# The last tile of a two-layer recurrent block: gate layer before soma layer, the modulation row earlier, beta added in channel layout

### What is the reference?

```python
def block(x):
    y = x + einsum('bnh,boh->bno', x, W) + b          # subject layer
    ctx = causal_ema(y, tau_ctx)
    wg = sigmoid(concat([y, ctx]) @ Wg.T + bg)         # gate layer
    h1 = gelu(y @ Wn1.T + bn1)                         # hidden
    mod = 0.5 + sigmoid(h1 @ Wn2.T + bn2)              # modulation, 2 values per position
    traces = [causal_ema(y * wg * mod[..., d], tau[d]) for d in range(2)]
    temporal = sum(softmax(blend, 0)[d] * traces[d] for d in range(2))
    gate = sigmoid(temporal @ Wtemp.T + btemp)         # temporal layer
    soma = gelu(y @ Wsoma.T + bsoma)                   # soma layer
    out = (soma * gate) @ Wout.T                       # output layer
    return y + layernorm(out) * gamma + beta
```

### Which lines change?

All of it is in tile 7, the last one, and at the end of tile 6.

- TensorE no longer does tile 7's soma layer at the end of tile 6. It starts tile 7 with the gate layer, in psB (banks 1, 3, 0, 2), follows with the soma layer in psA, then the temporal layer in psB again.
- ScalarE's activations of tile 7 are reordered to match, soma chunks between the blended traces.
- ScalarE adds beta to y in channel layout (into xraw) at the end of tile 6. The two transpositions of tile 7 read xraw and both lie inside the traces; GpSimd's addition of beta is left out for tile 7.
- VectorE finishes the modulation row inside tile 6's norm, and SyncE sends it ahead of tile 6's stores.
- The output layer of tile 7 does all four row tiles of chunk 1 before the low parts are complete, as other tiles do.
- Tile 6 leaves the hardware loop of tiles 4 to 6 and is written out on its own; 4 columns are added to a small constant.

```diff
--- before
+++ after
...
 CTX_ORDER = (2, 3, 0, 1)
+LAST_BANK = (1, 3, 0, 2)
...
 V_BG, V_BSOMA, V_BTEMP, V_BN1, V_BLEND = 0, 4, 8, 12, 13
-V_COLS = 21
+V_BETA = V_BLEND + 8
+V_COLS = 25
...
...
                 spread_mod(n + 1)
                 residual(n + 1)
+            spread_mod(7)
             store(6)
-            spread_mod(7)
             residual(7)
...
...
                             m.then_inc(t_mm, 1)
-            def output_layer(n, early):
+            def last_gate_layer(n):
+                for o in range(KT):
+                    if o == 0:
+                        pe.wait_ge(y_hi, n * KT + KT)
+                    if o == 2:
+                        pe.wait_ge(h1_hi, n + 1)
+                    if o == 3:
+                        pe.wait_ge(mod_th, n + 1)
+                    bank = psB[:, LAST_BANK[o]]
+                    for k in range(KT):
+                        split_mm(bank, cols(wg, k, o), pair(ys, k), k == 0, False)
+                    for i, k in enumerate(CTX_ORDER):
+                        if o == 0:
+                            pe.wait_ge(ctx_lo, n * KT + i + 1)
+                        m = split_mm(bank, cols(wg, KT + k, o), pair(cts, k), False, i == KT - 1)
+                    m.then_inc(g_mm, 1)
+            def last_soma_layer(n):
+                pe.wait_ge(ln_centred, n * KT)
+                for o in range(KT):
+                    for k in range(KT):
+                        m = split_mm(psA[:, o], cols(wsoma, k, o), pair(ys, k), k == 0, k == KT - 1)
+                    m.then_inc(s_mm, 1)
+            def last_temporal_layer(n):
+                for k in range(KT):
+                    pe.wait_ge(bl_lo, n * KT + k + 1)
+                    for o in range(KT):
+                        if k == 0:
+                            pe.wait_ge(g_th, n * KT + o + 1)
+                        m = split_mm(psB[:, LAST_BANK[o]], cols(wtemp, k, o), pair(cts, tr_slot(k)),
+                                     k == 0, k == KT - 1)
+                        if k == KT - 1:
+                            m.then_inc(t_mm, 1)
+            def output_layer(n, early, last=False):
...
...
                     for j in row_tiles:
                         if k == 0:
-                            need(pe, t_th, n * KT + j + 1)
+                            need(pe, soma_done if last else t_th, n * KT + j + 1)
                         with_high(k, j)
...
...
                     m.then_inc(o_mm, 1)
-            def step(n, first=False, last=False, boundary=False):
+            def step(n, first=False, boundary=False, before_last=False):
                 gate_layer(n, first)
                 if boundary:
                     pe.wait_ge(w1_lo, KT)
-                if not last:
-                    subject_layer(n + 1)
+                subject_layer(n + 1)
                 temporal_layer(n, first)
-                if not last:
-                    hidden(n + 1)
+                hidden(n + 1)
                 if first:
                     weights(END)
-                output_layer(n, early=(range(KT), range(2) if last else range(KT)))
-                if not last:
-                    modulation(n + 1)
+                output_layer(n, early=(range(KT), range(KT)))
+                modulation(n + 1)
+                if not before_last:
                     soma_layer(n + 1)
+            def last_step(n):
+                last_gate_layer(n)
+                last_soma_layer(n)
+                last_temporal_layer(n)
+                output_layer(n, early=(range(KT), range(KT)), last=True)
...
...
                     act.activation(y[:, o], psB[:, o], ACT.Identity, bias=bsubj[:, b, o:o + 1])
                     act.activation(ys[:, o, HI], psB[:, o], ACT.Identity, bias=bsubj[:, b, o:o + 1]).then_inc(y_hi, 1)
+            def residual_with_beta(n):
+                act.wait_ge(y_hi, n * KT + KT)
+                act.wait_ge(xl, n * KT + KT)
+                for o in range(KT):
+                    act.activation(xraw[:, o], y[:, o], ACT.Identity, bias=vec[:, V_BETA + o:V_BETA + o + 1])\
+                       .then_inc(yb_done, 1)
...
...
                 split_blend(n, KT - 1)
-            def temporal_gates(n):
+            def last_gates(n):
+                def gate(o):
+                    act.wait_ge(g_mm, n * KT + o + 1)
+                    if o >= 2:
+                        act.wait_ge(blended, n * KT + o - 1)
+                    act.activation(th[:, o % 2], psB[:, LAST_BANK[o]], ACT.Tanh, bias=half_b[:, V_BG + o:V_BG + o + 1],
+                                   scale=0.5).then_inc(g_th, 1)
+                def soma_chunk(o):
+                    act.wait_ge(s_mm, n * KT + o + 1)
+                    act.activation(soma[:, o], psA[:, o], ACT.Gelu, bias=vec[:, V_BSOMA + o:V_BSOMA + o + 1])\
+                       .then_inc(soma_done, 1)
+                act.wait_ge(sg_lo, n * KT)
+                gate(0)
+                gate(1)
+                split_blend(n, 0)
+                gate(2)
+                split_blend(n, 1)
+                gate(3)
+                act.wait_ge(sg_raw, n * KT)
+                soma_chunk(0)
+                split_blend(n, 2)
+                soma_chunk(1)
+                soma_chunk(2)
+                soma_chunk(3)
+                split_blend(n, 3)
+            def temporal_gates(n, last=False):
                 def gate(i):
...
                     else:
                         need(act, res_in, (n + 1) * RES_DMAS * 16)
-                    act.activation(gate_slots[i], psA[:, i], ACT.Tanh,
+                    act.activation(gate_slots[i], psB[:, LAST_BANK[i]] if last else psA[:, i], ACT.Tanh,
                                    bias=half_b[:, V_BTEMP + i:V_BTEMP + i + 1], scale=0.5).then_inc(t_th, 1)
...
...
                 high(3)
-            def step(n, b_next, last=False, boundary=False):
+            def step(n, b_next, boundary=False, before_last=False):
                 if boundary:
...
...
                     gates(n, late_x=n + 1)
                 else:
-                    if not last:
-                        split_x(n + 1)
+                    split_x(n + 1)
                     gates(n)
-                if not last:
-                    make_y(n + 1, b_next)
-                    split_ctx(n + 1, (0, 1))
+                make_y(n + 1, b_next)
+                split_ctx(n + 1, (0, 1))
                 temporal_gates(n)
-                if not last:
-                    hidden(n + 1)
-                    split_ctx(n + 1, (2, 3))
-                    modulation(n + 1)
+                hidden(n + 1)
+                split_ctx(n + 1, (2, 3))
+                modulation(n + 1)
+                if before_last:
+                    residual_with_beta(n + 1)
+                else:
                     soma_act(n + 1)
+            def last_step(n):
+                last_gates(n)
+                temporal_gates(n, last=True)
...
             step(0)
-            with pool.Fori(1, TILES) as n:
+            with pool.Fori(1, TILES - 1) as n:
                 step(n)
+            inv_std(TILES - 1)
...
...
                 minus(cts[:, tr_slot(c), LO], tr0[:, c % 2], cts[:, tr_slot(c), HI]).then_inc(bl_lo, 1)
-            def turn(n, i):
+            def turn(n, i, source=y):
...
                     need(dve, res_in, n * RES_DMAS * 16 + i * QUADS * 16)
                 for j in range(PAIR):
-                    rows_j = y[:, :, (i * PAIR + j) * P:(i * PAIR + j + 1) * P]
+                    rows_j = source[:, :, (i * PAIR + j) * P:(i * PAIR + j + 1) * P]
                     dve.transpose(turning[:, :, j].rearrange("p b (k f) -> p b k f", k=KT),
                                   rows_j.rearrange("p k (t b) -> p b k t", b=P // QP)).then_inc(turned, 1)
-            def traces(n, boundary=False):
+            def traces(n, boundary=False, last=False):
                 STEPS = 6
...
...
                     if boundary and c == 1:
                         x_low(n + 1)
-                    if c == 1:
+                    if c == 1 and not last:
                         turn(n, 1)
+                    if last and c == 0:
+                        dve.wait_ge(yb_done, KT)
+                        turn(n, 0, xraw)
+                    if last and c == 1:
+                        turn(n, 1, xraw)
                 blend_low(n, KT - 1)
...
...
                 def finish(j):
                     need(dve, ln_centred, n * KT + j + 1)
-                    need(dve, res_beta, n * KT + j + 1)
+                    if last:
+                        dve.wait_ge(res_in, (n + 1) * RES_DMAS * 16)
+                    else:
+                        need(dve, res_beta, n * KT + j + 1)
                     need(dve, ln_rstd, n * KT + j + 1)
...
...
                     if j == 2:
                         finish(0)
+                if before_last:
+                    modulation(n + 1)
                 need(dve, ln_stats, n * KT + KT)
...
...
                 link(dve.memset(ctx_last[:], 0.0))
```

(42 more changed lines are left out.)

### Where does the old version spend its time?

How to read it: one execution, slowest core, us unless ns; L and a number is a source line. 1 busy time by engine, 2 the same in 40 slices (tenths; PEclk the granted TensorE clock), 3 DMA queues, 4 the chain that set the end, 5 groups by cost and what they waited for, 6 DMA issues and landing times.

```text
span 583.2 us, 7063 instructions
## 1 busy us (share of the span) xinstructions
PE 561.4 (96%) x2452; PEld 460.4 (79%) x2452; DVE 494.3 (85%) x744; ACT 205.9 (35%) x342; POOL 80.9 (14%) x108
## 2 busy tenths in 40 slices
PE   8989978999999999999999999999999999999975
PEld 7768847888888888888878888888888888888853
DVE  4999999599995999869996899959999599984986
ACT  4763144311633144233452314432263324421130
POOL 0400040100410021200302004010042002120042
PEclk9999998999999999999999999999999999999999
DMA  7473300213002230141102130021300220022101
GB/s 233 165 227 81 108 0 1 110 37 109 0 19 93 45 96 0 72 144 39 71 1 103 43 108 1 0 109 36 108 0 28 93 47 14 0 75 69 38 0 72
DMA packets 29947, 37.82 MB, mean 65 GB/s; under 512 B 3030, under 2 KB 19414, under 8 KB 29030
## 3 DMA queue, kind: packets, MB, share of 16 engines
q1 hardware_dynamic: 29490, 37.53, 21.2%
q10 hardware_dynamic: 436, 0.01, 0.0%
HBM read 20.73 MB, written 8.42 MB: 50 GB/s over the span
## 4 chain that ended last, share of the span: by engine, by line
PE 69%; DVE 23%; ACT 3%; DMA 2%; issue 2%; SPq 1%; POOL 0%; DVEq 0%; ACTq 0%; POOLq 0%
PE psA L281 10%; PE psA L282 10%; PE psA L283 10%; PE psB L282 9%; PE psB L283 9%; PE psB L281 9%; DVE tr L793 5%; PE psA L377 5%; PE psA L378 5%; PE psA L381 4%; DVE tr L660 3%; DVE th L660 2%; DVE ys L663 2%; DVE cts L663 1%; DMA xraw<-in_x_t 1%
## 5 line engine op out<-in xcount | busy, mean ns | idle before, releaser
L625 POOL TENSOR_TENSOR res<-res,beta_b 128x512 f32<-128x512 f32 x32 | 50.6, 1612 | 332.9 <-DVE cts L663 332.9
L793 DVE TENSOR_TENSOR_SCAN tr<-decay,tr_last,tr 128x512 f32<-128x512 f32 x64 | 78.5, 1269 | 0.0
L516 ACT ACTIVATE th<-psA,half_b 128x512 f32<-128x512 f32 x32 | 21.9, 687 | 105.3 <-PE psA L283 105.3
L377 PE MATMUL psA<-wout,xs_sgs 128*128 128x512 f32 x128 | 51.1, 400 | 6.9 <-ACT xs_sgs L536 6.3
L281 PE MATMUL psA<-cts,wtemp 128*128 128x512 f32 x128 | 50.1, 391 | 3.0 <-DVE cts L663 3.0
L281 PE MATMUL psA<-cts,wg 128*128 128x512 f32 x128 | 50.0, 391 | 1.8 <-DVE cts L663 1.6
L508 ACT ACTIVATE cts<-tr 128x512 fp32r<-128x512 f32 x32 | 20.2, 633 | 89.2 <-DVE tr L800 89.0
L378 PE MATMUL psA<-wout,xs_sgs 128*128 128x512 f32 x128 | 50.5, 395 | 0.0
L282 PE MATMUL psA<-cts,wtemp 128*128 128x512 f32 x128 | 49.8, 389 | 0.0
L283 PE MATMUL psA<-cts,wg 128*128 128x512 f32 x128 | 49.8, 389 | 0.0
L282 PE MATMUL psA<-cts,wg 128*128 128x512 f32 x128 | 49.8, 389 | 0.0
(11 more groups left out here) (136 smaller groups left out, 1203.3 us busy)
## 6 DMA issues: line engine op xcount, KB each, us to landing
res<-normed SPq DMA_DIRECT2D x64, 128.0 KB, 2.7
out<-res SPq DMA_DIRECT2D x32, 256.0 KB, 2.0
xraw<-in_x_t SPq DMA_DIRECT2D x7, 1024.0 KB, 4.9
mod<-mod_rows SPq DMA_DIRECT2D x8, 512.0 KB, 3.5
xraw<-in_x_t SPq DMA_DIRECT2D x4, 256.0 KB, 4.8
res<-in_w_subj SPq DMA_DIRECT2D x4, 256.0 KB, 5.3
res<-in_w_g SPq DMA_DIRECT2D x4, 256.0 KB, 3.5
xraw<-in_w_subj SPq DMA_DIRECT2D x1, 1024.0 KB, 5.1
```

Source lines behind the costliest of these rows:

```text
L377: pe.matmul(psA[:, j], a, wout[:, k, HI], start=k == 0, stop=False)
L516: act.activation(th[:, o % 2], psA[:, o], ACT.Tanh, bias=half_b[:, V_BG + o:V_BG + o + 1], scale=0.5)\
L625: pool.tensor_tensor(res[:, j], res[:, j], beta_b[:], ALU.add).then_inc(res_beta, 1)
L793: dve.tensor_tensor_scan(buf, decay[:, 1 + d:2 + d].to_broadcast([P, N]), buf, tr_last[:, d, c:c + 1], ALU.mult, ALU.add).then_inc(trace, 1)
```

### How fast was the old version?

| | us |
|---|---|
| device time, median of 3 | 586.67 |
| the three runs | 586.21, 587.69, 586.67 |
| span of the profiled execution, first to last instruction | 583.2 |
| TensorE busy | 561.4 (96%) |
| VectorE busy | 494.3 (85%) |
| ScalarE busy | 205.9 (35%) |
| GpSimd busy | 80.9 (14%) |
| mean granted TensorE clock | 0.995 of full |

### What was expected?

Two chains meeting in the last tile bound the end, TensorE becoming the limit after the change. Terms 3.2 + 1.8 + 0.5 − 0.5 = 5.0 us gave 581.7 us, expected between 580.2 and 584.2.

### Did it help?

The edit saved 0.74% of the run time.

| | before | after |
|---|---|---|
| device time, median (us) | 587.18 | 582.41 |
| lowest to highest | 586.21 to 587.80 | 582.05 to 582.59 |
| ratio, 95% interval | | 0.9926, 0.9909 to 0.9944 |
| span of the profiled execution | 583.2 | 580.1 |
| VectorE busy | 494.3 | 491.2 |

The kernel is 4.8 us faster (587.18 − 582.41); the prediction had 581.7 us. The median of before is over four runs here, the three of the first table and one of 587.80 us. The profiled execution after took 582.25 us, 2.15 more than its span.

A forecast was written before the change was run, and what follows sets the result against it.

The forecast's parts named there:

- The traces start some 9 us earlier, and TensorE becomes the limit: 3.2 us.: Tile 7: traces end near 552, not 559; TensorE's queue puts the last temporal chunk at about 556.7, not 559.96, gaining 3.2 us.
- The modulation row is what admits the earlier start.: Before tile 7's traces: the row becomes the later input; sent inside tile 6's norm, its broadcast should land near 524.5.
- The gating of the last tile is about 1.8 us shorter because beta leaves GpSimd, and the subtraction behind it about 0.5.: Tile 7's first two VectorE gatings: 3.09 us should fall by about 1.8 without GpSimd's additions, the following subtraction slightly too.
- The second term: Tile 7's gatings: GpSimd no longer adds beta across them; about 1.8 us come back, a little more on the subtraction.
- TensorE returns about 0.5 us in the output layer.: Tile 7's output layer: four row tiles of chunk 1, not two, before the low parts are in, costing about 0.5 us.
- Norm and store behind are as before.: Kernel end: after tile 7's first statistics, expected near 566.6 instead of 571.59, norm and store stay unchanged.
- ScalarE's four additions fall in idle time.: ScalarE, end of tile 6: its four additions of beta fall in idle time; no term in the sum.
- Tile 6's stores behind the modulation row, or its written-out code, cost something.: Slower case: stores waited for inside the traces plus stalls in unrolled code slip the traces over 8 us; about 589, chance 0.03.

### Why the time came out as predicted, and what the sum had wrong

The main cause is the order of the last tile's layers. The change as a whole took the kernel from 587.18 to 582.41 us, against 581.7 predicted. With the gate layer ahead of the soma layer (its PSUM banks, and the first transposition inside the traces, go with it), and the modulation row, the beta and the early part of the output layer put back as they were, the kernel took 581.89 us against 586.49. The tails are compared in one profile of each kernel, from the first norm statistics of tile 6 to the end: 4.34 us shorter by the order alone, 4.48 by the whole change. Of the 4.34, 3.28 us lie ahead of the first temporal activation and 1.03 in the gating, which GpSimd's additions cross less when the traces end earlier.

- **The traces start some 9 us earlier, and TensorE becomes the limit: 3.2 us.** Right. The first trace came 8.8 us earlier, TensorE then ran without a gap through gate, soma and temporal layers, and the first temporal activation came 3.30 us earlier. The last channel chunk's data waited 3.9 us for TensorE; before, TensorE had waited 1.53 us for them and 1.17 us for the chunk before. The rounded lengths (22, 11 and 8 us from 516.0) add up to 557.0, not to the 556.7 that was stated; the chunk came 3.18 us earlier, counted from tile 6's statistics, so the stated value was the better one.
- **The modulation row is what admits the earlier start.** True as a wait (2.77 us of VectorE's idle time ahead of the first trace end with that DMA), but worth nothing alone: with the row sent late again the traces started 2.4 us later and the tail grew by 0.08 us (582.09 us timed). The slack behind the traces takes it up. It counts only where beta stays on GpSimd, as the next step shows.
- **The gating of the last tile is about 1.8 us shorter because beta leaves GpSimd, and the subtraction behind it about 0.5.** The size was right (2.23 us from the first temporal activation to the last low part), the step that gave the credit failed: "The second term: beta is no longer added by GpSimd". With beta back on GpSimd and all else changed, its four additions ended 0.5 us before the gating, the first two gatings still took 1.29 us and the tail was the same (66.05 and 66.09 us; 582.90 us timed, which is too coarse to decide it alone). The additions are released by the end of the traces, which the new order with the early row puts 5.6 us before the gating instead of 1.9. Either measure clears the gating: beta moved alone, in the old order, made the tail 2.3 us shorter (584.56 against 586.78 us timed). They don't add up. With the order alone, and the modulation row late, the additions crossed the gating once more and the pair took 3.16 us. The sum came out although the credit was wrong, because it counted this gain only once.
- **TensorE returns about 0.5 us in the output layer.** The mechanism was right, the term too small: 1.04 us. With the gating short, TensorE, which starts the output layer 0.2 us after its temporal layer, still has 1.2 us of early work when the last low parts are ready. With two row tiles early instead of four, and all else changed, the kernel took 580.87 us and the tail was 1.06 us shorter, so this part of the change is a loss. That loss also hides what the early row and the moved beta bring together: with two row tiles early the tail was 66.23 us by the order alone and 65.03 us with both of them.
- **Norm and store behind are as before.** Right: 11.61 and 11.62 us from the first statistics to the end.
- **ScalarE's four additions fall in idle time.** Right: they end 2.3 us before its first gate activation of tile 7, and the first trace waits for the modulation row.
- **Tile 6's stores behind the modulation row, or its written-out code, cost something.** Neither showed: VectorE didn't wait for the stores in the traces, and TensorE was busy throughout from 460 to 560 us.

The sum was 5.0 us; the tail gave 4.5 and the timed medians 4.8. All of the missing half microsecond of the tail is in the output layer's term. The two medians of before, 586.67 us at the prediction and 587.18 beside the changed kernel, differ by as much.

How VectorE and GpSimd met in the kernel before, by timelines of short windows (the lines of the two engines overlap in time, and the first POOL line holds two additions, the second of them also shown by itself):

```profile
561.76 1.41 DVE L660 SCALAR_TENSOR_TENSOR th<-th,soma 128x512 f32<-128x512 f32 x1 [1.85 <-ACT th L531]
563.09 1.76 DVE L660 SCALAR_TENSOR_TENSOR th<-th,soma 128x512 f32<-128x512 f32 x1
564.78 1.78 DVE L663 TENSOR_TENSOR xs_sgs<-th,xs_sgs 128x512 fp32r<-128x512 f32 x1
...
562.58 3.42 POOL L625 TENSOR_TENSOR res<-res,beta_b 128x512 f32<-128x512 f32 x2
564.26 1.74 POOL L625 TENSOR_TENSOR res<-res,beta_b 128x512 f32<-128x512 f32 x1
```

The two engines alternate: GpSimd additions start at 562.58 and 564.26, VectorE instructions end at 563.17, 564.85 and 566.56, each about 0.6 us after such a start or after the last addition's end at 566.00. Each VectorE instruction takes 1.4 to 1.8 us instead of 0.65 to 0.69, and the additions 5.91 us in all instead of the 5.04 that they took with VectorE idle. The Trainium skill, "SBUF — State Buffer", section "SBUF: two separate sides", says that a VectorE instruction with two SBUF inputs contends with a GpSimd instruction that reads SBUF, and that the one that comes second waits for the whole of the other. The trace agrees with that: all three VectorE instructions have both inputs in SBUF, and each is delayed by 0.8 to 1.1 us, somewhat less than the 1.26 us that one addition takes with VectorE idle (5.04 for four).

### What carries over to other kernels?

In a last tile that has no following tile to fill its waits, put first, on the engine with the longest queue, what feeds the longest serial chain elsewhere; here 11 us of TensorE work moved behind the chain's input brought nearly the whole gain. Two remedies for the same collision are not two terms of a sum: ask what is left for the second once the first has moved the release of the work. And when a wait is shortened, look again at the work that is to fill it. Before the change TensorE did two row tiles early and still waited 0.64 us for the last low parts. Four row tiles, some 1.4 us more of matmuls, delayed the end by 1.0 us once the gating was short.

### What did the runs show of the hardware that was not expected?

- The stretch from 90 to 100 us, behind a TensorE wait of 4.1 us, had a granted clock of 0.89 in the profile of before and 0.75 in that of after, with the same work on TensorE; it moved all that follows by 1.4 us, a third of what the change brought. A span of one execution can't carry a difference of this size; marks inside the tail can: from the mark in tile 6 to the first temporal activation, the five kernels with the new order took 45.02 to 45.06 us.
- The broadcast of the modulation row takes longer from its issue to its landing when tile 6's stores are issued right behind it, 4.4 us against 3.4 with the stores ahead of it (4.4 in all three kernels with the stores behind, 3.4 to 3.7 in the four with the stores ahead):

```profile
mod<-mod_rows SPq DMA_DIRECT2D x1, 512.0 KB, 4.4
...
mod<-mod_rows SPq DMA_DIRECT2D x1, 512.0 KB, 3.4
```

The first line is of the changed kernel, the second of the one with the row sent late again (the last number is the us to landing). The step before it, from the write's issue to the broadcast's issue, is shorter ahead of the stores: 1.22 us (520.33 to 521.55) against 1.70 (522.83 to 524.53). From the write's issue to the first trace that waits for the row it is 5.68 us with the stores behind and 5.12 with them in front. So the row was issued 3.0 us earlier and the traces gained 2.4. That the transfers share the DMA engines is the likely reason; no run separates it.
